# Two attention layers in one kernel: the second pair's scores in other banks, maxima copied by VectorE, quotients in halves

**Trace summary.** One profiled execution on the slowest core, in us unless ns is written; L12 is line 12 of the kernel. 1 busy time (PEld: TensorE's weight loads), 2 busy tenths in 40 slices (PEclk: granted clock), 3 DMA queues, 4 the chain that ended last, 5 costly groups with the idle time before them and its releaser, 6 DMA issues.

```text
span 79.4 us, 2230 instructions; the slowest of 8 cores (76.4 to 79.4 us)
## 1 busy us (share of the span) xinstructions
PE 66.4 (84%) x938; PEld 45.7 (58%) x938; DVE 45.9 (58%) x84; ACT 34.2 (43%) x69; POOL 36.0 (45%) x63
## 2 busy tenths in 40 slices
PE   5689998495999799998999998894699969999400
PEld 5556585264869376876887775553735624388200
DVE  0233457959933920608975946499901999286650
ACT  1530840499460212775728699629555310010000
POOL 7989869400089980001570150554499390002020
PEclk9999999999999999999999999999759999999985
DMA  0979999999989300000000000000000000000303
GB/s 3 269 130 268 252 289 280 243 273 419 314 265 242 102 0 0 0 8 0 0 12 0 4 8 0 8 0 4 0 0 8 0 0 0 0 0 0 132 0 132
DMA packets 3994, 7.28 MB, mean 92 GB/s; under 512 B 392, under 2 KB 2316, under 8 KB 3856
## 3 DMA queue, kind: packets, MB, share of 16 engines
q1 hardware_dynamic: 3824, 7.00, 30.6%
q10 hardware_dynamic: 160, 0.15, 0.5%
HBM read 6.62 MB, written 0.52 MB: 90 GB/s over the span
## 4 chain that ended last, share of the span: by engine, by line
PE 61%; DVE 16%; issue 8%; DMA 4%; ACT 3%; POOL 2%; POOLq 1%; ACTq 1%; DVEq 0%
PE pv L430 10%; DVE m L975 5%; PE st L598 5%; PE pv L550 4%; PE sn L451 4%; DMA sel_sb<-in_sel 4%; PE st L523 4%; PE st L564 3%; DVE kb1h L951 3%; PE st L378 3%; PE pr L415 2%; PE pr L405 2%; DVE rec L1001 2%; PE pv L431 2%; PE pr L366 2%
## 5 line engine op out<-in xcount | busy, mean ns | idle before, releaser
L975 DVE TENSOR_REDUCE m<-sn 128x8 f32<-128x512 f32 x16 | 10.3, 684 | 7.9 <-PE sn L457 7.9
L777 ACT ACTIVATE pT<-st 128x512 f32<-128x512 f32 x12 | 7.2, 600 | 7.8 <-PE pr L529 4.5
L430 PE MATMUL pv<-xT_sb,wq_sb 128*128 128x256 f32 x32 | 7.9, 391 | 0.0
L842 POOL TENSOR_TENSOR qm<-q,consts_sb 128x1024 f32<-128x1024 f32 x4 | 7.6, 1911 | 0.8 <-ACT q L713 0.8
L302 POOL CAST m1p<-m 128x64 bf16<-128x64 f32 x2 | 0.7, 328 | 15.0 <-DVE m L975 15.0
L777 ACT ACTIVATE pT<-pr 128x512 f32<-128x512 f32 x12 | 7.2, 604 | 0.0
L983 DVE TENSOR_REDUCE m<-sn 128x8 f32<-128x512 f32 x8 | 5.1, 682 | 3.0 <-PE sn L472 3.0
L951 DVE SCALAR_TENSOR_TENSOR kb1h<-pv,consts_sb 128x1024 fp32r<-128x1024 f32 x4 | 5.1, 1280 | 2.5 <-PE pv L366 2.5
L430 PEld LDWEIGHTS pv<-xT_sb,wq_sb 128*128 128x128 f32 x32 | 5.8, 189 | 1.2 <-issue 0.2
L598 PE MATMUL st<-wo_sb,o 128*128 128x512 f32 (+1 forms) x16 | 5.7, 499 | 0.0
L898 POOL TENSOR_TENSOR rstd<-vare,minus_half 128x1 f32<-128x1 f32 x2 | 1.1, 556 | 9.6 <-DVE vare L1042 9.6
(11 more groups left out here) (145 smaller groups left out, 155.1 us busy)
## 6 DMA issues: line engine op xcount, KB each, us to landing
wq_sb<-in_wq SPq DMA_DIRECT2D x2, 512.0 KB, 12.5
wo_sb<-in_wo SPq DMA_DIRECT2D x1, 1024.0 KB, 15.5
cn_sb<-in_cn SPq DMA_DIRECT2D x2, 256.0 KB, 5.7
cT_sb<-in_cT SPq DMA_DIRECT2D x1, 512.0 KB, 7.6
wkv_sb<-in_wkv SPq DMA_DIRECT2D x1, 512.0 KB, 9.2
xT_sb<-in_xT SPq DMA_DIRECT2D x1, 512.0 KB, 9.6
lora_b_sb<-in_lora_b SPq DMA_DIRECT2D x2, 256.0 KB, 12.7
xn_sb<-in_xn SPq DMA_DIRECT2D x2, 256.0 KB, 12.7
```

The costliest lines, as they stand in the source:

```text
L430: mm(o, wq_sb[:, k, r, :], xT_sb[:, k, :], start=(r % 2 == 0 and k == 0), stop=False)
L777: f(pT[:, unit % RING], SCORES[unit % 4][:], ACT.Exp, scale=scale).then_inc(ac_ex, 1)
L842: g.tensor_tensor(dst, src.unsqueeze(2).to_broadcast(shape), sel.unsqueeze(1).unsqueeze(3).to_broadcast(shape), ALU.mult).then_inc(done, 1)
L975: v.tensor_reduce(m1[:, j, :, s, :, 2 * two:2 * two + 2].rearrange("p a n c -> p c a n"), SN[s][:].rearrange("p (c a n t) -> p c a n t", c ...
```

**Timings so far.**

- time, median of 3 runs: 80.92 us (80.52 to 80.93)
- profiled execution, its own time: 81.23 us
- its span on the slowest core (5): 79.4 us
- spans of the other cores: 76.4 to 77.5 us
- TensorE busy on core 5: 66.4 us, 84%
- VectorE, ScalarE, GpSimd busy on core 5: 45.9, 34.2, 36.0 us
- share of the chain that ended last: TensorE 61%, VectorE 16%

**Reference program.**

```python
# layer 0: x (32, 64, 512), ctx (32, 64, 512); 32 heads of 16, 8 groups of keys and values
q = x @ Wq + 2 * (x @ Aq @ Bq)              # likewise k, v from ctx with 8 * 16 columns
scores = einsum('bhqd,bhtd->bhqt', q, k) / sqrt(16)
context = einsum('bhqt,bhtd->bhqd', softmax(scores), v)
h = x + context @ Wo + 2 * (context @ Ao @ Bo)
# layer 1: queries, keys and values all from ctx, channels on axis 1, 8 chunks of 64 positions
q, k, v = (ctx.transpose(0, 2, 1) @ W.T + b).reshape(N, 8, 64, 8, 8)
attn = softmax(einsum('bnqhd,bnkhd->bnhqk', q, k) / sqrt(8) + masked)
out = (einsum('bnhqk,bnkhd->bnqhd', attn, v) @ W_out.T + b_out).transpose(...) * mask + h
return (out - mean(out)) * rsqrt(var(out) + 1e-5)
```

**Change tried.** For the second pair, the first-layer scores go to the banks `SN[0]`, `PV[0]`, `ST[0]`, `PR[0]`; the turned maxima of that pair are copied by VectorE in place of ScalarE, between two sets of second-layer divisors. The first pair's quotients are made in two halves of the heads, and its output product in two parts, the low-rank product between them. The second pair's output is cut in pieces of 320 and 192 columns, where it was 256 and 256. Values, low-rank products and outputs get other banks, and the order on TensorE changes from the third group of first-layer maxima on.

```diff
+        SCORES0 = [SCORES, [SN[0], PV[0], ST[0], PR[0]]]
         Q0 = PV[1]
         VALUES1 = PV[0]
-        VALUES0 = [SN, PR]
-        LOW_O = [SN[1], PR[1]]
+        VALUES0 = [[ST[1], PR[1]], [SN[0], ST[0]]]
+        LOW_O = [PR[1], ST[0]]
         TURNED0 = [ST[0], SN[1]]
-        OUT1 = [PV[1], PV[0]]
-        OUT0 = [[ST[0], ST[0]], [ST[1], PV[1]]]
+        OUT1 = [PV[1], SN[1]]
+        OUT0 = [[PR[0], PR[0]], [ST[1], PV[0]]]
+        CUTS = [(0, HALF, H), (0, HALF + S, H)]
+        PIECES = 2, 1
...
             def scores0(j):
-                pe.wait_ge(ac_ex, unit)
-                pe.wait_ge(ac_mt, 3 + j)
-                pe.wait_ge(ac_q0, 2)
+                if j == 0:
+                    pe.wait_ge(ac_ex, unit)
+                    pe.wait_ge(ac_mt, 3)
+                    pe.wait_ge(ac_q0, 2)
+                else:
+                    pe.wait_ge(ac_odd1, 4)
+                    pe.wait_ge(ac_ex, ST0_UNITS[0] + 2)
+                    pe.wait_ge(dv_mt0, 1)
...
-            def outputs0(j, cols):
+            def outputs0(j, piece, rs):
+                cols = slice(CUTS[j][piece], CUTS[j][piece + 1]) if j else slice(0, H)
...
                 if j == 0:
-                    pe.wait_ge(ac_ex, ST0_UNITS[1] + UNITS0)
-                elif cols.start:
-                    pe.wait_ge(ac_y, 1)
+                    pe.wait_ge(dv_n0, 2)
-                for r in range(REP):
+                for r in rs:
                     mm(o, o0[:, j, r]..., wo_sb[:, r, cols], start=(r == 0), stop=False)
-                pe.wait_ge(ac_low, 3 + j)
-                mm(o, low_o[...], bo_sb[:, cols], start=False, stop=True)
+                if rs[-1] == REP - 1:
+                    pe.wait_ge(ac_low, 3 + j)
+                    mm(o, low_o[...], bo_sb[:, cols], start=False, stop=True)
...
             values1(1, 0)
+            maxima0(0, 1)
             scores1(1, 1)
-            maxima0(0, 1)
-            values1(1, 1)
+            outputs1(0, 0)
             maxima0(1, 1)
             turn_maxima0(0)
-            outputs1(0, 0)
+            values1(1, 1)
             scores0(0)
             turn_maxima0(1)
             outputs1(0, 1)
             scores0(1)
+            outputs1(1, 0)
             values0(0, 0)
             values0(0, 1)
-            outputs1(1, 0)
-            outputs1(1, 1)
             values0(1, 0)
             values0(1, 1)
+            outputs1(1, 1)
+            outputs0(0, 0, (0, 1))
             low_rank_out(0)
-            outputs0(0, slice(0, H))
+            outputs0(0, 0, (2, 3))
             low_rank_out(1)
-            outputs0(1, slice(0, HALF))
-            outputs0(1, slice(HALF, H))
+            outputs0(1, 0, range(REP))
+            outputs0(1, 1, range(REP))
...
 ScalarE:
             exps(ST1_UNITS[1] + 4, SCALE1, SCORES)
+            copy_maxima0()
             copy_values1(1, 1)
-            copy_maxima0(0)
             exps(ST0_UNITS[0], SCALE0, SCORES0[0])
-            copy_maxima0(1)
+            exps(ST0_UNITS[1], SCALE0, SCORES0[1])
             add_bias(0)
-            exps(ST0_UNITS[1], SCALE0)
             add_bias(1)
...
 VectorE:
+            def copy_maxima0():
+                dve.wait_ge(pe_mt, 4)
+                v.tensor_copy(mT0[:, 1], TURNED0[1][:].bitcast(BF16)[:, 0:UNITS0 * P]).then_inc(dv_mt0, 1)
+            def quotients0(j, piece):
+                rs = slice(piece * REP // PIECES[j], (piece + 1) * REP // PIECES[j])
+                cols = slice(rs.start * S, rs.stop * S)
                 ... (reciprocal, two shuffles, two products, each on cols alone)
...
             divisors1(1, 0)
+            copy_maxima0()
             divisors1(1, 1)
-            divisors0(0)
-            normalise0(0, 0)
-            normalise0(0, 1)
-            divisors0(1)
-            normalise0(1, 0)
-            normalise0(1, 1)
+            for j in range(PAIRS):
+                for piece in range(PIECES[j]):
+                    quotients0(j, piece)
```

More of the change, by code:

```diff
@@ L246, in build @@
         dv_mx = sem("dv_mx")
+        dv_mt0 = sem("dv_mt0")
         dv_r0 = sem("dv_r0")
@@ L563, in scores0 @@
                     for i, rows in tiles:
-                        mm(SCORES[i][:, b * 256:(b + 1) * 256], kb0[rows, 2 * j + b].rearrange("p g t -> p (g t)"),
+                        mm(SCORES0[j][i][:, b * 256:(b + 1) * 256], kb0[rows, 2 * j + b].rearrange("p g t -> p (g t)"),
                            q0[rows, 2 * j + b].rearrange("p r q -> p (r q)"), start=(b == 0), stop=False)
                 for i, rows in tiles:
-                    mm(SCORES[i][:], pick0_sb[rows], mT0[rows, j, :], start=False, stop=True).then_inc(pe_st, 1)
+                    mm(SCORES0[j][i][:], pick0_sb[rows], mT0[rows, j, :], start=False, stop=True).then_inc(pe_st, 1)
             def values0(j, b):
                 unit, banks = ST0_UNITS[j], VALUES0[j]
-                if b == 0 and j == 0:
-                    pe.wait_ge(ac_mt, 4)
                 pe.wait_ge(ac_ex, unit + UNITS0)
@@ L583, in low_rank_out @@
             def low_rank_out(j):
-                pe.wait_ge(dv_n0, 2 * j + 2)
+                pe.wait_ge(dv_n0, (4, 6)[j])
                 low_rank(2, LOW_O[j][:, 256:256 + P], o0[:, j].rearrange("p r b q -> p r (b q)"))
-            def outputs0(j, cols):
+            def outputs0(j, piece, rs):
+                cols = slice(CUTS[j][piece], CUTS[j][piece + 1]) if j else slice(0, H)
                 pe.wait_ge(ld_wo, 16)
@@ L592, in outputs0 @@
                 if j == 0:
-                    pe.wait_ge(ac_ex, ST0_UNITS[1] + UNITS0)
-                elif cols.start:
-                    pe.wait_ge(ac_y, 1)
-                o = OUT0[j][cols.start // HALF][:, cols]
-                for r in range(REP):
+                    pe.wait_ge(dv_n0, 2)
+                o = OUT0[j][piece][:, cols]
+                for r in rs:
                     mm(o, o0[:, j, r].rearrange("p b q -> p (b q)"), wo_sb[:, r, cols], start=(r == 0), stop=False)
-                pe.wait_ge(ac_low, 3 + j)
-                mm(o, low_o[:, j * P:(j + 1) * P], bo_sb[:, cols], start=False, stop=True).then_inc(pe_o0, 1)
+                if rs[-1] == REP - 1:
+                    pe.wait_ge(ac_low, 3 + j)
+                    mm(o, low_o[:, j * P:(j + 1) * P], bo_sb[:, cols], start=False, stop=True).then_inc(pe_o0, 1)
             def outputs1(j, half):
@@ L607, in outputs1 @@
                 else:
-                    pe.wait_ge(ac_odd1, 4)
+                    pe.wait_ge(dv_mt0, 1)
                 for n in range(2):
@@ L764, in copy_maxima1, with exps @@
                 f(mT1[:, j], (ST[1], ST[0])[j][:].bitcast(BF16)[:, 0:2 * P], ACT.Copy).then_inc(ac_mt, 1)
[L766 to L773, removed]
+            def copy_maxima0():
+                act.wait_ge(pe_mt, 3)
+                f(mT0[:, 0], TURNED0[0][:].bitcast(BF16)[:, 0:UNITS0 * P], ACT.Copy).then_inc(ac_mt, 1)
+            def exps(first, scale, banks):
+                for i, bank in enumerate(banks):
+                    unit = first + i
                     act.wait_ge(pe_st, unit + 1)
@@ L776, in exps @@
                         act.wait_ge(pe_pv, unit - RING + 1)
-                    f(pT[:, unit % RING], SCORES[unit % 4][:], ACT.Exp, scale=scale).then_inc(ac_ex, 1)
+                    f(pT[:, unit % RING], bank[:], ACT.Exp, scale=scale).then_inc(ac_ex, 1)
             def copy_values1(j, half):
@@ L810, in _ @@
             copy_maxima1(0)
-            exps(ST1_UNITS[0], SCALE1)
+            exps(ST1_UNITS[0], SCALE1, SCORES)
             high_q0(0)
@@ L814, in _ @@
             copy_values1(0, 0)
-            exps(ST1_UNITS[0] + 4, SCALE1)
+            exps(ST1_UNITS[0] + 4, SCALE1, SCORES)
             copy_maxima1(1)
             copy_values1(0, 1)
-            exps(ST1_UNITS[1], SCALE1)
+            exps(ST1_UNITS[1], SCALE1, SCORES)
             high_q0(1)
@@ L821, in _ @@
             copy_values1(1, 0)
-            exps(ST1_UNITS[1] + 4, SCALE1)
+            exps(ST1_UNITS[1] + 4, SCALE1, SCORES)
+            copy_maxima0()
             copy_values1(1, 1)
-            copy_maxima0(0)
-            exps(ST0_UNITS[0], SCALE0)
-            copy_maxima0(1)
+            exps(ST0_UNITS[0], SCALE0, SCORES0[0])
+            exps(ST0_UNITS[1], SCALE0, SCORES0[1])
             add_bias(0)
-            exps(ST0_UNITS[1], SCALE0)
             add_bias(1)
@@ L994, in copy_v0, with copy_maxima0 @@
                                           "p (j h m d) -> p h j m d", j=PAIRS, h=2, m=4)[:, dup]).then_inc(dv_v0, 1)
[L996 to L1001, removed]
+            def copy_maxima0():
+                dve.wait_ge(pe_mt, 4)
+                v.tensor_copy(mT0[:, 1], TURNED0[1][:].bitcast(BF16)[:, 0:UNITS0 * P]).then_inc(dv_mt0, 1)
+            def quotients0(j, piece):
+                at = PIECES[0] * j + piece
+                rs = slice(piece * REP // PIECES[j], (piece + 1) * REP // PIECES[j])
+                cols = slice(rs.start * S, rs.stop * S)
+                if piece == 0:
```

(24 more changed lines are left out.)

**After the run.** Run time went down by 4.9%.

The kernel after takes 76.58 us (median of 4 runs, 76.46 to 77.51) against 80.78 us for the kernel before (4 runs, 80.52 to 80.93): 4.2 us less. The ratio of the means is 0.951, with a 95% interval of 0.943 to 0.959. As a ratio it lies just inside, since 76.8 of the 80.92 us measured first is 0.949. The profiled execution took 76.46 us, its longest span 74.7 us.

What follows compares the result with a forecast made beforehand. TensorE was taken to set the end from 46 us on, only its pauses being savable. Savings of 1.3 + 0.2 + 0.6 + 0.4 = 2.5 us, plus half a microsecond for the slowest core's clock, gave 78.0 us, range 76.8 to 79.3.

Steps and rivals of the forecast that it cites:

- The sum of the schedule: TensorE's pauses from 46 us on: 1.3 + 0.2 + 0.6 and some 0.4 us saved, 2.5 us in all.
- The large pause: TensorE's 1.62 us before the second pair's first-layer scores; waiting for two banks instead of four leaves 0.3, saving 1.3 us.
- the maxima: First-layer maxima move up over a microsecond; last second-layer values then find exponentials done, 0.2 us after the new wait.
- The value products: Last second-layer values, 1.81 us against 1.10 elsewhere, no longer wait inside for exponentials: 0.7 us saved.
- The new wait for the first split: On TensorE, takes back about 0.5 us of the 0.7 us saved at the last second-layer values.
- Quotients in halves: Output product starts after half the 3.4 us, second pair's work fills TensorE meanwhile: the 0.59 us pause goes, 0.6 us.
- the small waits: Small waits between stages on TensorE, some 0.4 us saved.
- The narrow last piece: Closing add and statistics shorten by 0.2 us; weight loads that may no longer hide cost about as much.
- The slowest core's clock: Core 5 at clock 0.963, falling just after the large pause; without the pause it gains half a microsecond more.
- The way to a slower kernel: Low clock falls on the dense output products, costing two 2 us stretches: about 82.0 us; chance of slower 0.03.

**Why the prediction's sum for the schedule came out, and its figure for the clock did not.**

The main cause of the 4.2 us. About 2.5 us are a shorter schedule: the stretch from a value product near 45 us to the last matmul fell from 27.34 to 24.83 us on cores whose clock did not fall. About 1.7 us are a clock fall that no longer happens. In the profiled execution of the kernel before, core 5 was granted half the clock for about 3 us right behind a 1.41 us pause of TensorE, and its span was 79.4 us against at most 77.5 us on the others; in 10 of 14 further runs one to four cores showed the same low mean clock (0.961 to 0.963), and the slowest core sets the time. In 24 runs of the kernel after and of variants of it no core did. With nothing changed but 24 dummy matmuls in that pause, the kernel before took 79.10 us instead of 80.78 us, and every core kept its clock. From there to the 76.58 us of after are 2.52 us, the schedule's own figure. The four runs of before without a low clock took 79.12 to 79.61 us, which is 2.5 to 3.0 us above after.

- **The sum of the schedule**, forecast at 2.5 us, measured 2.51 us. Its terms were not as forecast, some too high and one too low, and the agreement of the total is partly luck.
- **The large pause and the maxima**, forecast at 1.3 us for the wait for two banks in place of four, and 0.2 us for the maxima that move up in the order. The scores of the second pair started 2.23 us earlier. Of that, 1.07 us are the pause, which shrank from 1.41 to 0.34 us (the 1.3 us came from the weight loads' idle time of 1.62 us, which begins before the matmuls' pause does). The other 1.16 us lie ahead of the pause, where the order changed, against 0.2 us forecast. The value products gave the 0.7 us that the prediction named, and TensorE's 0.31 us pause ahead of them went as well. The new wait for the first split came, at 0.54 us, but it took the place of two old ones of 0.33 and 0.24 us, so that it cost nothing net; the prediction had taken back 0.5 us for it. With the wait for all four exponentials put back alone the kernel took 77.52 us (0.94 us more), with the old order put back alone 77.96 us (1.38 us more, the value products back at 1.81 us and VectorE's copy 1.3 us later).
- **What ended the large pause.** The prediction followed the profile's row and named the last exponential, which ended at 55.27 us. It was ScalarE's copy of the turned maxima behind it, which ended at 55.75 us, 0.08 us before the weights of the scores were loaded. With order and wait as before but the copy on VectorE, the pause was 0.92 instead of 1.41 us. So 0.49 us of what the prediction gave to the banks are owed to the copy's move to VectorE.
- **Quotients in halves, and the small waits**, forecast at 0.6 us, the pause seen before, and at 0.4 us, for which the prediction named no wait. With the quotients in one piece, the new kernel took 77.76 us, 1.2 us more (1.13 us in the stretch to the last low-rank matmuls), and TensorE waited 1.28 us for them: in the shorter schedule the wait that halves avoid is larger than the old one. Net, from the start of the scores to the last matmul, after gained only 0.28 us over before (2.51 less 2.23) where both terms together had been put at 1.0 us. VectorE needs 3.9 us for both halves and 3.3 us for the whole, and its chain now reaches the second low-rank product at the same moment as TensorE (64.77 us against 64.82 us).
- **The narrow last piece**, forecast as a draw. The ten matmuls of 320 columns and the ten of 192 take 4.59 us together, twice 256 columns took 4.58 us, so the weight loads stayed hidden. From the last add to the last normalisation took 1.92 us instead of 2.06 us. That makes 0.1 us.
- **The slowest core's clock**, forecast at half a microsecond, measured 1.7 us. This is the term that was mis-sized, and it makes 1.2 of the 1.4 us by which the time came out below the forecast. The mechanism was right: the prediction saw the fall on core 5, saw that it came behind the pause, and had a 2 us longer span in hand. It then counted a quarter of that and gave no reason. But the times of before were 80.52 to 80.93 us, while a slowest span of 77.5 us and the 1.8 us between span and time would have given 79.3 us: by that reckoning each of the three runs had a fall.
- **The way to a slower kernel**, half clock on the dense output products instead, did not come: in the profiled execution of after every core is granted 1.00 from 44 us to the end of its last matmul. Its price was not added up rightly either: two stretches of 2 us less the 2.5 us gained, from 80.9 us, make 82.4 us and not 82.0 us.

What stays open is what sets the pause of before apart from the shorter ones, and why only some of the cores with the same pause lost their clock. It fell behind one of 1.41 us that followed a stretch with several small pauses (TensorE busy 1.5 to 1.7 of 2 us between 50 and 52 us), and did not fall behind 1.26 us after an unbroken stretch, nor behind 0.92 us with the old order. No run has 1.41 us behind an unbroken stretch, so that pause and stretch are not told apart.

**What to carry to other kernels.**

Where a kernel on all cores is timed by its slowest one, compare its time less a fixed offset with the spans of the undisturbed cores; if the time is longer in every run, look for what the odd core's clock did and what pause stood ahead of it, and fill that pause with dummy matmuls as a test, which leaves the schedule as it is as long as they take no longer than the pause (24 of them did here, 28 did not). When a wait is for several things, list the end of each one and see which lies just ahead of the release, whatever the row names. And halves that cost the producer more than the whole still pay where the consumer has nothing else to do, down to the point where both chains end together.

**What the runs showed that I had not expected.**

- Behind a pause of 1.41 us one core was granted half clock for about 3 us, while the seven others had the same pause and kept theirs. By the mean clock this befell one to four of eight cores in 10 of 14 runs with the same program.
- A filler that is longer than its pause costs: 28 dummy matmuls took 1.74 us and moved the last matmuls by 0.34 us.
- A reciprocal of 128 columns took 0.96 us and one of 256 columns 1.76 us, a shuffle 0.30 and 0.44 us, a product 0.28 and 0.41 us: a half of either of the latter two takes about two thirds of the whole.
